# Twelve-sublayer decoder on eight cores: one program boundary removed, two small projections merged, TensorE's idle waits filled, expert roundings rearranged

## Chip, cores and metric

The kernel runs as one program on the 8 cores of a Trainium2 chip (two dies, cores 0 to 3 and 4 to 7). Each core has two of the 16 sequences and never talks to another core. The metric is the device time of the slowest core, in microseconds.

## The reference, cut to what matters

The residual stream `x` is (16, 128, 256). Twelve sublayers follow each other, four layers of attention, cross attention and feed forward, each as `x = x + f(layernorm(x))`. The change reaches the last four in their computation:

```python
# L2x: attention over the context with the normalised x as queries, scale 1/16, key mask
# L2f: 4 chunks of experts, top 1 of 8
# L3a:
state  = einsum('blh,hr->blr', x, Ws)          # 256 -> 32
action = einsum('blh,hr->blr', x, Wa)          # 256 -> 32
q      = einsum('bir,bjr->bij', state, action) / sqrt(32)
w      = softmax(where(causal, q, -inf))
out    = einsum('bij,bjh->bih', w, x) @ Wo.T + bo
# L3x: scores = einsum('bsd,bse->bde', q, ctx) / 16, softmax over axis 1, out = einsum('bde,bse->bsd', attn, ctx)
# L3f: 16 experts top 6 and a shared one, silu(g) * u, 25 chunks of 128 hidden features
```

All else (L0a to L2a) computes what it did.

## The kernel before

Every core keeps `x` (128 tokens by 2 sequences by 256) and the weights in SBUF. The sublayers run strictly one after the other; within one, the five engines run programs of their own that meet at semaphores. The order on every engine is written by hand. `SUBLAYERS` lists them: L0a, L0x, L0f, L1a, L1x, L1f, L2a, L2x, L2f, L3a, L3x, L3f, numbered k = 0 to 11.

**Parts.** `PARTS = (0, 3, 6, 9)` cuts the list into four blocks of engine programs. Each block ends on a barrier of all engines (shown as line L2961), after which SyncE clears the shared semaphores and a second part begins. Between sublayers of one part there is only the wait for `sublayer_done`.

**The norm between two sublayers.** VectorE adds the result to `x` (L1398 in L2f, L2617 in L2x and L3a, L2697 in L3x), takes the statistics (L212 or L231), GpSimd takes the inverse root (L251, in `invert_deviation`), VectorE scales (L267), TensorE transposes (L285), ScalarE copies the features out of PSUM (L294). TensorE has no work of its own from its last product to the transposes.

**`keep_clock(core, count)`** (L192) issues `count` products of the identity with itself, 128x128 in float32, two matmul instructions each, into an unused part of a PSUM bank. `STAY[k]` of them follow sublayer k, unless it is the last of its part; `WARM` of them stand ahead of the transposes in the first sublayer of a part. They read constants and wait for nothing.

**Float32r products.** The experts split each 128x768 chunk of weights into a high part (`ExpertWeights.round`, ScalarE, L383) and the rest (`ExpertWeights.rest`, GpSimd or VectorE, L390). L3a begins this for L3f: ScalarE rounds chunks 0 to 3 before it turns to its own norm, VectorE makes the rests of 0 to 2 after its norm, and GpSimd goes on with chunk 3 once L3f's `xn` is there. ScalarE's rounding of the selector (L373) opens L3x.

**L3a** (`token_attention`, `own`). For each sequence TensorE makes `state` and `action` (L2523, 32 columns of weights, 128 tokens moving, 16 instructions in all); ScalarE copies both to SBUF (L2559, L2560); then for each sequence scores (L2529) and values (L2532). VectorE adds the causal bias and takes the peak (L2600, L2603), ScalarE the exponential and the copy of the values (L2563, L2567), VectorE the division (L2606, L2609), TensorE the transpose (L2542), ScalarE its copy (L2570), TensorE the product with the values (L2547), VectorE the addition to `x` (L2617). L2x runs through the same function without the first stage. L3x multiplies at L2658 and L2664 with the softmax between.

Of the kernel before, what the change touches and what calls it, by code (L numbers as in the profile page):

```python
# [32 lines left out]
WARM = 2  # L33
STAY = (0, 12, 0, 12, 12, 0, 12, 6, 0, 6, 6, 0)
# [25 lines left out]
PARTS = (0, 3, 6, 9)  # L60
SEMS = 120
# [127 lines left out]
def keep_clock(core, count):  # L189

    for _ in range(count):
        core.nc.tensor.matmul(core.bank[1][:, D:D + P], core.ident, core.ident, start=True, stop=True)  # L192
# [61 lines left out]
def normalise(core, s, tokens=None, before_low=None):  # L254
# [22 lines left out]
    def tensor(pe):  # L277
        if n == 0:
            pe.wait_ge(core.const_loaded, 16)
        if n in PARTS:  # L280
            keep_clock(core, WARM)
# [822 lines left out]
def experts(core, name, E, top, kind, chunks, routed, exact_carve, **how):  # L1104
# [43 lines left out]
    @block.gpsimd  # L1148
    def _(pool):
        pool.wait_ge(s["xn_done"], B)  # L1150
        for i in range(AHEAD // 2 if name == "L0f" else AHEAD - 1, chunks):
            expert.rest(pool, nc.gpsimd, i)
# [142 lines left out]
def chosen_experts(core):  # L1295
# [33 lines left out]
    def _(pe):  # L1329
# [31 lines left out]
        share_tensor(pe)  # L1361
        pe.wait_ge(shareT_done, 1)
        pe.wait_ge(select_done, 1)
        for c in range(CH):
            if c == 2:
                pe.wait_ge(first_done, 2)
            nc.tensor.matmul(c_bank[c], select[:, c * P:(c + 1) * P], exact(shareT[:, :]), start=True, stop=True).then_inc(c_made, 1)
        for c in range(CH):
            last = down(c)
# [1106 lines left out]
def token_attention(core, name):  # L2476
# [14 lines left out]
    if own:  # L2491
        state, action, values = carve(B, P), carve(B, P), carve(B, D)
# [6 lines left out]
    keep_done, staged, staged_used = sem("keep_done"), sem("staged"), sem("staged_used")  # L2499
# [13 lines left out]
    def _(pe):  # L2513
        n_tensor(pe)
        pe.wait_ge(s["features_done"], B)
        if own:
            for b in range(B):
                if b == 0:
                    pe.wait_ge(core.weights_loaded[name], 16)

                for wn, bank in (("s", t_bank[b]), ("a", y_bank[b])):
                    for k in range(KD):
                        last = nc.tensor.matmul(bank[0:32, 0:P], w[wn][:, k * 32:(k + 1) * 32], core.xnT[:, k, b, :],  # L2523
                                                start=(k == 0), stop=(k == KD - 1))
                last.then_inc(sa_made, 1)
        for b in range(B):
            if own:
                pe.wait_ge(sa_done, b + 1)
                nc.tensor.matmul(s_bank[b][:, 0:P], state[0:32, b, :], action[0:32, b, :],  # L2529
                                 start=True, stop=True).then_inc(scores_made, 1)  # L2530
# [4 lines left out]
            else:  # L2535
# [3 lines left out]
                last.then_inc(scores_made, 1)  # L2539
        for b in range(B):  # L2540
# [439 lines left out]
```

## Time and profile before

| | |
|---|---|
| median of 3 runs | 630.85 us (628.35 to 632.83) |
| the profiled execution | 629.97 us |
| its span, slowest core (core 0) | 628.2 us |
| spans of the 8 cores | 621.7 to 628.2 us |
| busy on core 0 | PE 541.4 (86%), PEld 447.6, DVE 395.5 (63%), ACT 326.5, POOL 259.8 us |

The profiled execution's time is 1.77 us more than its span: what lies around the first and last instruction. Times of rows are us from the span's start. PE is TensorE's matmuls, PEld its weight loads, DVE VectorE, ACT ScalarE, POOL GpSimd, PEq TensorE's sequencer. A row of the timeline has its start, its length, engine, line, operation, what it writes and reads, the number of instructions merged into it, and in brackets the idle time before it with what ended it. A granted clock of 1.00 is 2.4 GHz, 0.50 is 1.2 GHz.

### The profile page before, as it was taken

The page shows a single profiled execution, that of the slowest core. Times are in us where ns is not written, and L with a number is a line of the kernel's source. Part 1 is how long each engine was busy: PE and PEld are TensorE (multiplying, and loading weights), DVE is VectorE, ACT ScalarE, POOL GpSimd, SP SyncE. Part 2 cuts the span into 40 slices and gives each one's busy share as a digit, 9 for nine tenths or more (in the row PEclk, how much of TensorE's full clock was granted, in tenths as well). Part 3 has the DMA queues.
Part 4 walks back from the last instruction along what each step waited for, and adds up shares of the span by engine and source line. Part 5 has one row for each costly group of instructions (what it writes and reads, how often), then busy time and mean ns, then how long its engine had stood idle before and what let it go on. Part 6 is the DMA issues. An engine that isn't in the chain of part 4 may idle for free. (4 is left out here: it accounts for less than half of the span.)

```text
span 628.2 us, 10514 instructions; the slowest of 8 cores (621.7 to 628.2 us)
## 1 busy us (share of the span) xinstructions
PE 541.4 (86%) x3680; PEld 447.6 (71%) x3680; DVE 395.5 (63%) x1043; ACT 326.5 (52%) x729; POOL 259.8 (41%) x233
## 2 busy tenths in 40 slices
PE   3999977898799789988969999869778888689997
PEld 2999974554699689984447888855445567469997
DVE  2578766899355356676876544237898845465554
ACT  4877733997664465533456664311233433336663
POOL 2556534011556254404695754203243311015884
PEclk9999997799899699999999998888779998579999
DMA  8970009200380660006000006605000039300000
GB/s 259 323 262 2 2 1 316 104 1 2 104 308 2 204 207 2 2 1 235 1 2 1 2 0 220 226 1 216 1 1 0 1 128 333 159 0 2 1 3 18
DMA packets 4084, 57.33 MB, mean 91 GB/s; under 512 B 576, under 2 KB 832, under 8 KB 1856
## 3 DMA queue, kind: packets, MB, share of 16 engines
q1 hardware_dynamic: 4032, 56.66, 26.5%
q8 instruction: 30, 0.49, 0.3%
q14 instruction: 22, 0.18, 0.1%
HBM read 56.40 MB, written 0.26 MB: 90 GB/s over the span
## 5 line engine op out<-in xcount | busy, mean ns | idle before, releaser
L390 POOL TENSOR_TENSOR exact_parts<-arena,exact_parts 128x768 fp32r<-128x768 f32 x36 | 66.5, 1849 | 31.0 <-PE bank L1205 23.7
L251 POOL TENSOR_TENSOR norm_sb<-norm_sb,half_sb 128x1 f32<-128x1 f32 x24 | 13.7, 580 | 92.5 <-DVE norm_sb L216 50.9
L383 ACT ACTIVATE exact_parts<-arena 128x768 fp32r<-128x768 f32 (+1 forms) x43 | 34.5, 823 | 30.3 <-PE bank L1205 24.9
L1170 PE MATMUL bank<-exact_parts 128*128 128x256 f32 x156 | 41.1, 285 | 0.0
L1171 PE MATMUL bank<-exact_parts 128*128 128x256 f32 x156 | 40.8, 283 | 0.0
L192 PE MATMUL bank<-const_sb 128*128 128x128 f32 x148 | 23.3, 320 | 15.5 <-PEq L2961 11.1
L1271 DVE TENSOR_TENSOR exact_parts<-bank,exact_parts 128x256 fp32r<-128x256 f32 x39 | 16.5, 424 | 30.9 <-ACT exact_parts L1231 30.8
L192 PEld LDWEIGHTS bank<-const_sb 128*128 128x128 f32 x148 | 22.9, 236 | 17.0 <-issue 11.8
L490 PE MATMUL bank<-exact_parts 128*128 128x256 f32 x96 | 26.6, 297 | 6.0 <-ACT exact_parts L589 6.0
L917 ACT ACTIVATE arena<-arena 128x256 f32<-128x256 f32 x64 | 29.0, 504 | 5.1 <-DVE arena L984 5.1
L1176 PE MATMUL bank<-exact_parts 128*128 128x256 f32 x156 | 31.4, 283 | 0.0
L2106 POOL TENSOR_TENSOR arena<-arena 128x1024 f32<-128x1024 f32 x8 | 15.2, 1900 | 36.1 <-DVE arena L2234 36.1
L1171 PEld LDWEIGHTS bank<-exact_parts 128*128 128x128 f32 x156 | 29.9, 192 | 0.0
L1170 PEld LDWEIGHTS bank<-exact_parts 128*128 128x128 f32 x156 | 29.9, 192 | 0.0
L456 POOL TENSOR_TENSOR exact_parts<-arena,exact_parts 128x512 fp32r<-128x512 f32 x16 | 23.4, 1466 | 11.2 <-ACT exact_parts L589 11.2
L1472 POOL TENSOR_TENSOR exact_parts<-arena,exact_parts 128x768 fp32r<-128x768 f32 x8 | 16.2, 2029 | 28.2 <-ACT exact_parts L1603 28.2
L2123 PE MATMUL bank<-arena,xn_features 128*128 128x512 f32 x48 | 27.1, 709 | 0.9 <-ACT xn_features L294 0.5
L849 PE MATMUL bank<-const_sb,arena 128*128 128x128 f32 x128 | 21.2, 296 | 6.6 <-ACT arena L910 5.5
L984 DVE CUSTOM_DVE_ANT_0 arena<-arena 128x256 f32<-128x256 f32 x64 | 26.7, 453 | 0.0
L491 PE MATMUL bank<-exact_parts 128*128 128x256 f32 x96 | 25.7, 288 | 0.0
L642 DVE TENSOR_TENSOR exact_parts<-arena,exact_parts 128x768 fp32r<-128x768 f32 x16 | 21.9, 1367 | 4.8 <-ACT exact_parts L589 4.8
L978 DVE TENSOR_TENSOR arena<-bank,arena 128x512 f32<-128x512 f32 x32 | 21.6, 678 | 4.7 <-PE bank L833 4.7
(404 smaller groups left out, 1845.1 us busy)
## 6 DMA issues: line engine op xcount, KB each, us to landing
arena<-in_w_L0a SPq DMA_DIRECT2D x7, 1280.0 KB, 22.5
arena<-in_w_L3late SPq DMA_DIRECT2D x1, 8064.0 KB, 27.7
arena<-in_w_L2a SPq DMA_DIRECT2D x1, 6800.0 KB, 24.8
arena<-in_w_L1a SPq DMA_DIRECT2D x1, 6280.0 KB, 23.0
arena<-in_w_L1x SPq DMA_DIRECT2D x1, 6272.0 KB, 22.6
arena<-in_w_L0f SPq DMA_DIRECT2D x1, 6088.0 KB, 23.4
arena<-in_w_L1f SPq DMA_DIRECT2D x1, 3608.0 KB, 13.8
arena<-in_w_L3f SPq DMA_DIRECT2D x1, 1552.0 KB, 14.1
```

The lines of the kernel that those rows point to most:

```text
L192: core.nc.tensor.matmul(core.bank[1][:, D:D + P], core.ident, core.ident, start=True, stop=True)
L383: self.nc.scalar.activation(exact(self.high[:, i % self.slots, :]), self.chunk(i), ACT.Copy).then_inc(self.high_done, 1)
L390: on.tensor_tensor(exact(self.low[:, i % self.low_slots, :]), self.chunk(i), self.high[:, i % self.slots, :], ALU.subtract).then_inc(self. ...
L456: nc.gpsimd.tensor_tensor(low(r, part), pairs[:, r, lo:hi], wh[:, r % SLOTS, lo:hi], ALU.subtract).then_inc(wl_vo_done, 1)
L490: nc.tensor.matmul(bank, wide(high(h // 2, part))[:, i, k, :], xh[:, k, :], start=(k == 0), stop=False)
L491: nc.tensor.matmul(bank, wide(high(h // 2, part))[:, i, k, :], xl[:, k, :], start=False, stop=False)
L917: last = nc.scalar.activation(probs[:, u % SM, half * D:(half + 1) * D], sm[:, u % SM, half * D:(half + 1) * D], ACT.Exp, bias=peak_neg[:, ...
L984: last = nc.vector.tensor_tensor_reduce(out=part, in0=part, in1=fill[:, half * D:(half + 1) * D], scale=1.0, scalar=3e38, op0=ALU.add, op1 ...
L1170: nc.tensor.matmul(banks[n], high[:, n * KD + k, :], xh[:, k, :], start=(k == 0), stop=False)
L1171: nc.tensor.matmul(banks[n], high[:, n * KD + k, :], xl[:, k, :], start=False, stop=False)
L1176: last = nc.tensor.matmul(banks[n], low[:, n * KD + k, :], xh[:, k, :], start=False, stop=(k == KD - 1))
L2123: last = nc.tensor.matmul(piece_bank(n)[:, :], xcur[:, k, i * P:(i + 1) * P], rhs[:, k, :], start=(k == 0), stop=(k == KD - 1))
```

## The change

- `PARTS` becomes (0, 3, 6): no boundary in front of L3a. `SEMS` becomes 125.
- `STAY` becomes (0, 12, 14, 12, 12, 14, 12, 10, 10, 10, 10, 0) and also holds behind the last sublayer of a part, ahead of its barrier; `WARM` becomes 3.
- `keep_clock` takes the bank it writes to, and is issued inside L2f (2 and 2), L2x and L3a (2 and 5) and L3x (7).
- L3a makes `state` and `action` of both sequences as one product with 64 columns of weights and 256 moving; the values of sequence 0 come before the scores, those of sequence 1 after both.
- ScalarE rounds chunks 0 and 1 in L3a and 2 and 3 at L3x's end; VectorE makes the rests of 0 and 1 in L3a, and GpSimd starts at 2 in L3f.

```diff
-WARM = 2
-STAY = (0, 12, 0, 12, 12, 0, 12, 6, 0, 6, 6, 0)
+WARM = 3
+STAY = (0, 12, 14, 12, 12, 14, 12, 10, 10, 10, 10, 0)
-PARTS = (0, 3, 6, 9)
-SEMS = 120
+PARTS = (0, 3, 6)
+SEMS = 125
@@ def keep_clock(core, bank, count)
-        core.nc.tensor.matmul(core.bank[1][:, D:D + P], core.ident, core.ident, start=True, stop=True)
+        core.nc.tensor.matmul(bank[:, D:D + P], core.ident, core.ident, start=True, stop=True)
@@ experts, gpsimd
-        for i in range(AHEAD // 2 if name == "L0f" else AHEAD - 1, chunks):
+        for i in range(AHEAD // 2, chunks):
             expert.rest(pool, nc.gpsimd, i)
@@ chosen_experts, tensor
         share_tensor(pe)
+        keep_clock(core, y_bank, 2)
         pe.wait_ge(shareT_done, 1)
...
+        keep_clock(core, y_bank, 2)
         for c in range(CH):
             last = down(c)
@@ token_attention
-        state, action, values = carve(B, P), carve(B, P), carve(B, D)
+        state, action, values = carve(B * P), carve(B * P), carve(B, D)
+    idle_bank = core.bank[2] if not own else core.bank[7]
@@ token_attention, tensor
         n_tensor(pe)
+        keep_clock(core, idle_bank, 2)
         pe.wait_ge(s["features_done"], B)
         if own:
-            for b in range(B):
-                if b == 0:
-                    pe.wait_ge(core.weights_loaded[name], 16)
-
-                for wn, bank in (("s", t_bank[b]), ("a", y_bank[b])):
-                    for k in range(KD):
-                        last = nc.tensor.matmul(bank[0:32, 0:P], w[wn][:, k * 32:(k + 1) * 32], core.xnT[:, k, b, :],
-                                                start=(k == 0), stop=(k == KD - 1))
-                last.then_inc(sa_made, 1)
-        for b in range(B):
-            if own:
-                pe.wait_ge(sa_done, b + 1)
-                nc.tensor.matmul(s_bank[b][:, 0:P], state[0:32, b, :], action[0:32, b, :],
-                                 start=True, stop=True).then_inc(scores_made, 1)
+            pe.wait_ge(core.weights_loaded[name], 16)
+            for k in range(KD):
+                last = nc.tensor.matmul(t_bank[0][0:64, 0:N], w["sa"][:, k * 64:(k + 1) * 64],
+                                        core.xnT[:, k, :, :].rearrange("p b t -> p (b t)"), start=(k == 0), stop=(k == KD - 1))
+            last.then_inc(sa_made, 1)
+
+            def make_values(b):
...
+            make_values(0)
+            pe.wait_ge(sa_done, 2)
+            for b in range(B):
+                nc.tensor.matmul(s_bank[b][:, 0:P], state[0:32, b * P:(b + 1) * P], action[0:32, b * P:(b + 1) * P],
+                                 start=True, stop=True).then_inc(scores_made, 1)
+            make_values(1)
...
+        keep_clock(core, idle_bank, 5)
@@ token_attention, scalar
-            for i in range(AHEAD):
+            for i in range(AHEAD // 2):
                 expert.round(act, i)
...
-            for b in range(B):
-                act.wait_ge(sa_made, b + 1)
-                nc.scalar.copy(state[0:32, b, :], t_bank[b][0:32, 0:P])
-                nc.scalar.copy(action[0:32, b, :], y_bank[b][0:32, 0:P]).then_inc(sa_done, 1)
+            act.wait_ge(sa_made, 1)
+            nc.scalar.copy(state[0:32, :], t_bank[0][0:32, 0:N]).then_inc(sa_done, 1)
+            nc.scalar.copy(action[0:32, :], t_bank[0][32:64, 0:N]).then_inc(sa_done, 1)
@@ token_attention, vector
-            for i in range(AHEAD - 1):
+            for i in range(AHEAD // 2):
                 expert.rest(dve, nc.vector, i)
@@ column_cross_attention, tensor, behind the scores
+        keep_clock(core, core.bank[0], 7)
@@ column_cross_attention, scalar, behind the exponentials
+        for i in range(AHEAD // 2, AHEAD):
+            expert.round(act, i)
@@ program, in_turn
-                if name == "tensor" and k + 1 < part[-1] + 1 and STAY[k]:
-                    keep_clock(core, STAY[k])
+                if name == "tensor":
+                    keep_clock(core, core.bank[1], STAY[k])
```

The host packs `Ws` and `Wa` side by side as `sa` in the weights of L3a.

## Rows read from the trace of the kernel before

**Rows 1.** The cores of the profiled execution: span, mean granted TensorE clock
```profile
core 0: 628.2 us, clock 0.935
...
core 7: 622.9 us, clock 0.947
```

**Rows 2.** By stretch: length, busy PE PEld DVE ACT POOL, granted clock, DMA
```profile
209.20:218.90 9.70, 9.39 (x40) 8.38 (x39) 3.74 (x12) 6.49 (x11) 3.65 (x3) 0.50 1.01 331
421.00:427.40 6.40, 5.93 (x9) 2.43 (x10) 1.47 (x3) 0.77 (x2) 0.00 (x0) 0.50 0.42 145
538.00:554.00 16.00, 14.17 (x47) 10.38 (x48) 7.29 (x23) 6.44 (x18) 0.00 (x0) 0.50 0.22 92
566.00:624.00 58.00, 57.51 (x478) 57.24 (x479) 32.55 (x90) 33.79 (x74) 39.90 (x22) 1.00 0.01 2
```

**Rows 3.** Timeline, core 0, the boundary in front of L3a (start us, us)
```profile
536.02 1.07 POOL L251 TENSOR_TENSOR norm_sb<-norm_sb,half_sb 128x1 f32<-128x1 f32 x2 [2.62 <-DVE norm_sb L242]
...
537.93 1.20 PE L192 MATMUL bank<-const_sb 128*128 128x128 f32 x4 [3.70 <-PEq L2961]
...
537.97 3.04 ACT L383 ACTIVATE exact_parts<-arena 128x768 fp32r<-128x768 f32 x4 [5.37 <-PEq L2961]
...
538.00 0.73 DVE L267 TENSOR_SCALAR arena<-x_tokens,norm_sb 128x256 f32<-128x256 f32 x2 [1.92 <-PEq L2961]
```

**Rows 4.** Timeline, core 0, the boundary in front of L1a and L1a's start
```profile
206.81 1.05 POOL L251 TENSOR_TENSOR norm_sb<-norm_sb,half_sb 128x1 f32<-128x1 f32 x2 [6.52 <-DVE norm_sb L242]
...
208.71 0.74 PE L192 MATMUL bank<-const_sb 128*128 128x128 f32 x4 [3.70 <-PEq L2961]
...
213.95 0.21 ACT L1619 ACTIVATE arena<-arena 128x16 f32<-128x16 f32 x1 [1.57 <-DVE arena L1670]
...
216.72 1.22 PE L1549 MATMUL bank<-arena,const_sb 128*128 128x256 f32 x2
```

**Rows 5.** Timeline, core 0, inside L3a
```profile
541.60 3.62 PE L2523 MATMUL bank<-xn_features,arena 128*32 128x128 f32 x16 [1.63 <-ACT xn_features L294]
...
545.15 0.79 PE L2529 MATMUL bank<-arena 32*128 32x128 f32 x2
...
545.87 2.08 PE L2532 MATMUL bank<-arena,xn_features 128*128 128x256 f32 x4
...
547.99 0.37 ACT L2567 COPY arena<-bank 128x256 f32<-128x256 f32 x1 [0.99 <-PE bank L2532]
...
553.85 0.43 DVE L2617 TENSOR_TENSOR x_tokens<-bank,x_tokens 128x256 f32<-128x256 f32 x1
```

**Rows 6.** Timeline, core 0, L2a and L2x: TensorE at the full clock, then falling
```profile
505.32 1.99 PE L2175 MATMUL bank<-arena 128*128 128x256 f32 x8
...
511.81 2.84 PE L192 MATMUL bank<-const_sb 128*128 128x128 f32 x24
...
519.36 1.74 PE L2547 MATMUL bank<-ctx_tokens,arena 128*128 128x256 f32 x4
...
520.89 2.62 PE L192 MATMUL bank<-const_sb 128*128 128x128 f32 x12
```

**Rows 7.** Timeline, core 7, L2f's end and L3a
```profile
532.51 0.76 DVE L1398 TENSOR_TENSOR x_tokens<-bank,x_tokens 128x256 f32<-128x256 f32 x2 [1.52 <-PE bank L1354]
...
544.85 0.48 PE L2529 MATMUL bank<-arena 32*128 32x128 f32 x2
...
549.06 0.42 DVE L2617 TENSOR_TENSOR x_tokens<-bank,x_tokens 128x256 f32<-128x256 f32 x1
```

**Rows 8.** Timeline, core 0, L2a's first products
```profile
422.00 6.49 PE L2123 MATMUL bank<-arena,xn_features 128*128 128x512 f32 x8 [0.47 <-ACT xn_features L294]
...
425.89 0.69 DVE L2245 TENSOR_TENSOR arena<-bank,arena 128x512 f32<-128x512 f32 x1 [5.02 <-PE bank L2123]
```

**Rows 9.** Timeline, core 0, L3x
```profile
559.63 2.80 PE L2664 MATMUL bank<-arena,ctx_features 128*128 128x256 f32 x8 [2.03 <-DVE arena L2693]
...
562.47 0.42 DVE L2697 TENSOR_TENSOR x_tokens<-bank,x_tokens 128x256 f32<-128x256 f32 x1 [0.38 <-PE bank L2664]
```

More of the change, by code:

```diff
@@ L186, in exact, with keep_clock @@
     return a.bitcast(F32R)
-def keep_clock(core, count):
+def keep_clock(core, bank, count):
     for _ in range(count):
-        core.nc.tensor.matmul(core.bank[1][:, D:D + P], core.ident, core.ident, start=True, stop=True)
+        core.nc.tensor.matmul(bank[:, D:D + P], core.ident, core.ident, start=True, stop=True)
 def norm_of(core, n, b):
@@ L280, in tensor @@
         if n in PARTS:
-            keep_clock(core, WARM)
+            keep_clock(core, core.bank[1], WARM)
         for b in range(B):
@@ L2498, in token_attention @@
         expert = core.expert_weights["L3f"]
-    keep_done, staged, staged_used = sem("keep_done"), sem("staged"), sem("staged_used")
+    keep_done = sem("keep_done")
+    idle_bank = core.bank[2] if not own else core.bank[7]
     sa_made, sa_done, v_made, v_done = sem("sa_made"), sem("sa_done"), sem("v_made"), sem("v_done")
@@ L2534, in _ @@
                 last.then_inc(v_made, 1)
-            else:
+            make_values(0)
[4 more added lines that the diff above has]
+            make_values(1)
+        else:
+            for b in range(B):
                 for k in range(KD):
@@ L2892, in arrays_of @@
         "b_down": on_top(back(g["B_down"], g["sB_down"])), "select": twice(selector(9, 72, 8))})
+    both = np.concatenate([rows(i[f"L3_attn_W{n}"]).reshape(P, KD, 32) for n in "sa"], 2).reshape(P, -1)
     out["w_L3a"] = pack("L3a", {
-        "s": rows(i["L3_attn_Ws"]), "a": rows(i["L3_attn_Wa"]), "o": rows(T(i["L3_attn_Wo"])), "bo": spread(i["L3_attn_bo"])})
+        "sa": both, "o": rows(T(i["L3_attn_Wo"])), "bo": spread(i["L3_attn_bo"])})
     return out
```

## The prediction, made before the changed kernel was run

> **What bounds the kernel now.** I first read the spans and clocks of all cores [rows 1]. The slowest core is core 0, 628.2 us at a mean clock of 0.935; core 7 does the same work in 622.9 us at 0.947. So the cores differ by when their clock falls, and a change that touches the clock must be costed on the slow core and on an ordinary one. I then read busy time and granted clock by stretch [rows 2]. In L3f (566 to 624) TensorE is busy for 57.51 of 58.00 us at clock 1.00: nothing there can shrink, and whatever is gained ahead of it arrives at the end whole. Three stretches run at 0.50, which is 1.2 GHz: 9.7 us at L1a's start, 6.4 us at L2a's start, 16.0 us that are the whole of L3a. Each lies right behind a program boundary, where TensorE had been idle for 3.70 us [rows 3, 4]. That is where this change works. In L3a the timeline shows a single chain from engine to engine in which TensorE is busy for 14.17 of 16.00 us, so matmul time at half the clock is on the path [rows 2, 5].
>
> **The price of a fill.** Twelve of them (24 instructions) took 2.84 us at the full clock, 0.24 us each; six (12 instructions) took 2.62 us at half, 0.44 us each [rows 6].
>
> **The boundary in front of L3a, removed.** GpSimd ended the second inverse root at 536.02 + 1.07 = 537.09; VectorE scaled from 538.00 only, behind the barrier [rows 3]. Without it the scaling of sequence 0 starts behind the first root (about 536.6) and that of sequence 1 at 537.1, ends at 537.55. ScalarE's four roundings, 3.04 us from 537.97, end at 541.0 and then let the features through, which TensorE takes at 541.60 [rows 3, 5]. Two roundings now start when `x` is ready, about 535.1, and end at 536.7, ahead of the transposes. From the end of the scaling, transposes (0.35), a copy (0.35) and hand-overs give features at about 538.4; two fills (0.48) behind the transposes just fit there. Price of that cover if it fails: 0.1 us. TensorE starts L3a's products at 538.5 in place of 541.60: 3.1 us.
>
> **L3a at the full clock.** Between the sublayers STAY[8] puts ten fills (2.4 us) into the wait from 534.2 to 537.0, so TensorE isn't idle there; L2f ran at 1.00 ahead of it. I take it that the clock holds. The merged product is four instructions with 256 columns moving. Eight such took 1.99 us at the full clock [rows 6], so four take 1.0 us; the 16 instructions before took 3.62 us [rows 5]. Then values of sequence 0 (1.0 us, to 540.5) beside two ScalarE copies of 0.37 us, a price taken from the 128x256 copy [rows 5]; a 32-partition copy from other partitions isn't shown, its bounds are 0.25 (the old 128-column copies) and 0.5 us each, and TensorE's values hide most of it. Scores of both sequences end at 541.05. From there I use core 7, whose L3a ran its second half at the full clock: from the end of scores 1 (544.85 + 0.48 = 545.33) to the last addition (549.06) were 3.7 us [rows 7]. Since scores 1 now come right behind scores 0, VectorE's peak and ScalarE's copy of values 0 delay the second exponential by some 0.6 us more. So the last addition starts at 541.05 + 3.7 + 0.6 = 545.3, against 553.85 [rows 5]: **8.5 us** on core 0, boundary included. The five fills behind the scores end at about 543.2, after the first division (542.5) and before the second (543.9); TensorE works sequence 0's product only behind both transposes, so this costs nothing. Bounds: 9.4 us if the 0.6 isn't paid and the copies cost 0.25, 7.3 us if every fill and copy lies on the path. On core 7, which took 549.06 - 532.51 = 16.55 us for what took core 0 19.6, the same sum leaves about 5.5 us.
>
> **The boundaries that stay.** Fourteen fills take 3.3 us. In front of L1a they start at 205.0 and end at 208.35, while GpSimd, now last, ends at 206.81 + 1.05 = 207.86 [rows 4]. The barrier then waits for TensorE: a **new wait of 0.5 us at each of two boundaries**, with every engine's first work of L1a and L2a queued behind it. In return TensorE is idle for under 1 us and the clock should stay up. L1a's first work is a chain: small products, VectorE, ScalarE at 213.95, its logarithm, TensorE at 216.72 to 217.94, all while the matmuls took twice their time [rows 4]. Transposes save 0.3 us, the 14 small products 1.2, the gate sums ScalarE's turn by 1.6 in all, the pair at 216.72 another 0.6: 2.2 to 2.7 us by 219, I take 2.3, so **1.8 us** net. In L2a the first four of eight products ran from 422.00 to VectorE's first use at 425.89 [rows 8]; at the full clock half of that, 1.7 to 1.9 us, and 0.3 for the transposes: 2.0, net **1.5 us**. Bounds: gains 1.0 to 2.7 and 0.8 to 2.1 net; at worst the clock falls all the same and each boundary costs its 0.5. The third WARM fill (0.24 us) at the start lies ahead of weights that aren't there yet; behind the boundaries it delays sequence 0's transposes by up to 0.2 us, and sequence 1's, which decide, by nothing.
>
> **L2x, L2f, L3x.** In L2x TensorE waits for the softmax and its clock falls during the last products: four instructions in 1.74 us, where 1.0 is due [rows 6]. Two and five fills go where it waits; **0.5 us** gained, bounds 0 and 0.8. In L2f two and two fills (0.48 us each) fit the waits for the shares and the first rounding; 0.1 us lost, bounds 0 and 0.4. In L3x eight instructions took 2.80 us, the last at half clock, and `x` was added at 562.47 [rows 9]; seven fills (1.7 us) cover the softmax wait of 2.03 us, **0.8 us** gained. Against it, ten fills for six behind L2x, L3a and L3x last 2.4 us where the first transposes or products are due after some 2.1: 0.2 us lost at L3x's start, 0.1 at L3f's.
>
> **Roundings.** Chunks 2 and 3 on ScalarE at L3x's end: 1.6 us from about 560, in a wait that lasts to 564.98 on the old clock, free; uncovered they would cost 1.6 us. GpSimd's extra rest (1.8 us) comes first in L3f, is needed by the third chunk only, and TensorE spends 4 us before that, free; uncovered 1.8 us. VectorE's three rests in L3a were hidden behind TensorE; two of them end at 540.4, ahead of the scores.
>
> **The sum on core 0.** 8.5 + 1.8 + 1.5 + 0.5 + 0.8 - 0.1 - 0.2 - 0.1 = 12.7 us. The span goes from 628.2 to 615.5 us, the profiled execution's time (629.97) to 617.3. It stands 0.9 us below the median of the runs, so the median goes to **618 us**. Core 7: its L3x showed no fall, so 5.5 + 1.8 + 1.5 + 0.2 = 9.0, to 613.9; the slow core remains the slowest.
>
> **A page against this change.** All eight cores run dense matmuls in L3f at clock 1.00 [rows 2]. The Trainium skill, "TensorE: Matmul & The Clock Gate", section "Seeing it yourself", describes a peak-current limit that lowers a whole die's clock once three of its cores run dense matmuls. By it, denser TensorE work on all cores would slow the rest; the trace of before doesn't agree, as L3f is as dense as work gets and keeps its clock.
>
> **The rivals.**
> 1. The slow core's luck moves. Cores 0 and 7 differ by 5.3 us through falls that aren't all in the filled places. If a core takes its falls in L1f or L2a and gains only core 7's 9.0 us, the slowest ends at 619.2 and the median at 621.8. For it: the phases shift with every edit. Chance 0.17.
> 2. The fills don't hold the clock, in L3a or behind the barriers. Then L3a keeps the boundary's and the merged product's share only: products at 539, merged one 1.75, values 1.75, scores, values, five fills at 0.44, last addition near 549.5, 4.4 us gained; both boundaries cost 0.5; the rest nothing. 3.4 us in all, median 627.5. Against it: in front of L2x twelve fills were issued at the full clock and L2x began at it [rows 6]. Chance 0.08.
> 3. Slower: fills meet a clock that is already down. Each then takes 0.44 us. Fourteen ahead of a barrier end 6.2 us after the last product where GpSimd needs 2.9: 3.3 us lost twice; ten between sublayers take 4.4 us where 3.0 are free: 1.4 lost four times; L3x's seven 1.1. That is 13.3 us against the 4.4 of L3a: 9 us slower, 640. It decides once the clock is down at the end of L0f, L1f and L2f, which run at 1.00 today. Chance 0.02.
> 4. More TensorE work costs the die some clock elsewhere. The cores' spans price this: 0.012 of mean clock went with 5.3 us [rows 1]. That much lost again gives 623.3. Chance 0.05. (The limit on the page of the Trainium skill named above would be such a cost.)
> 5. The change is right but a chain it didn't touch (ScalarE's or VectorE's in L3a and L1a) takes half of the gain: 624.5 to 626. Chance 0.03.
>
> **How the numbers follow.** The forecast has 0.65. The range holds it with the bounds of its terms: all gains at their upper end are 2.9 us more, and the slow core may find 3 of the 5.3 us that part it from core 7, 612; with rivals 1 and 4 and the lower ends of L3a and the boundaries, 624. What a measurement of this kernel can tell from no change is about 1%, 6.3 us. Below 624.5: 0.65 + 0.17 + 0.05 = 0.87, and 0.01 of rival 5; within 1%: rival 2 and most of 5, 0.10; slower 0.02.
>
> **What would show it.** The stretch of L3a (last L2f addition to last L3a addition) near 11 us at clock 1.00; one row of four matmuls of 64 columns near 1.0 us; clock 1.00 behind both barriers, which lift some 0.5 us later after GpSimd's roots; VectorE's first use in L2a within 2.2 us of its first product; L3f unchanged. The prediction is wrong if the clock shows 0.50 in L3a or L1a, if fills overlap the time at which transposes are due by over 0.5 us, or if L3f waits for a rounded chunk.

## The result, and the profile after

Over 22 executions each, the changed kernel has a median of 627.27 us (618.4 to 659.27) and the kernel before 631.3 us. The ratio of the compared executions is 0.9877, 95% interval [0.985, 0.9904]: 1.2% faster. On the 630.85 us of the runs shown before, that is 623.1 us, against 618 predicted with a range of 612 to 624. Executions more than 1.5% above the fastest of their own kernel are left out of every ratio here, so a median of all executions can lie far from its ratio. Six of the 22 executions lie in the predicted range, the other 16 above it.

The times of the changed kernel fall into two groups with nothing between: six of 618.4 to 619.7 us, and the others from 625.7 us up. The cores of the profiled execution (626.84 us, one of the second group) show both; each row is a core's span and its mean granted TensorE clock, to be held against [rows 1].

```profile
core 0: 618.8 us, clock 0.961
core 1: 613.9 us, clock 0.969
core 2: 625.1 us, clock 0.932
core 3: 624.3 us, clock 0.929
core 4: 614.0 us, clock 0.966
core 5: 616.6 us, clock 0.966
core 6: 614.3 us, clock 0.963
core 7: 615.6 us, clock 0.969
```

Six cores end by 618.8 us; cores 2 and 3, neighbours, end 6 to 11 us later at a lower clock. The line of slices of the page, which is of core 2, says where (each digit is a slice of 15.6 us):

```profile
PEclk9999997899999999999989999788778887799999
```

From the 26th slice to the 35th it stands at 7 and 8. Windows on core 2 give the mean and, where no fall lies inside, the level; core 1 shows the same stretch undisturbed; the columns are those of [rows 2].

```profile
392.00:546.00 154.00, 140.97 (x736) 102.51 (x735) 96.28 (x220) 46.83 (x98) 37.10 (x30) 0.78 0.32 108
418.00:424.00 6.00, 4.66 (x23) 3.20 (x22) 0.83 (x3) 0.66 (x2) 0.18 (x1) 0.81 0.01 4
```
```profile
390.00:546.00 156.00, 132.44 (x808) 98.53 (x809) 104.58 (x253) 56.63 (x120) 38.32 (x32) 0.97 0.30 107
```

On cores 2 and 3 alone, the clock is granted at 0.81 from 388 to 547 us, with four falls to 0.50 of 3.4 us each in between. To see what the change itself did, I take cores without that stretch. The time from the last addition to `x` of one sublayer to that of the next, in us, read off VectorE's rows:

| | L1a | L1x | L1f | L2a | L2x | L2f | L3a | L3x | L3f | span |
|---|---|---|---|---|---|---|---|---|---|---|
| before, core 0 | 77.5 | 98.3 | 35.6 | 95.3 | 9.2 | 13.4 | 19.3 | 8.6 | 62.8 | 628.2 |
| before, core 1 | 77.1 | 98.9 | 34.0 | 94.7 | 9.6 | 14.7 | 16.2 | 8.1 | 62.7 | 622.6 |
| after, core 0 | 75.8 | 99.9 | 38.8 | 92.3 | 9.2 | 14.7 | 11.4 | 8.1 | 64.1 | 618.8 |
| after, core 1 | 75.7 | 98.9 | 34.0 | 91.5 | 9.2 | 14.7 | 11.4 | 8.1 | 64.2 | 613.9 |
| after, core 2 (at 0.81) | 75.7 | 98.9 | 37.2 | 98.1 | 10.0 | 15.4 | 12.0 | 8.1 | 62.8 | 625.1 |

The stretches of core 1 that answer to [rows 2]: the starts of L1a and L2a, then L2f's middle, L3a, and L3f's start and bulk.

```profile
209.00:219.00 10.00, 7.12 (x55) 6.59 (x55) 4.68 (x10) 7.90 (x14) 5.05 (x5) 1.00 1.10 371
412.00:419.00 7.00, 5.62 (x38) 4.46 (x38) 2.21 (x10) 0.66 (x2) 1.05 (x2) 1.00 0.20 47
517.50:521.00 3.50, 3.50 (x19) 3.50 (x18) 1.89 (x14) 1.24 (x4) 0.00 (x0) 0.52 0.86 295
526.30:537.70 11.40, 10.47 (x67) 8.30 (x66) 7.33 (x26) 5.09 (x14) 1.10 (x2) 1.00 0.38 129
551.90:555.30 3.40, 3.40 (x19) 3.40 (x17) 1.85 (x12) 2.59 (x6) 1.15 (x1) 0.51 0.00 0
560.00:612.00 52.00, 50.08 (x416) 49.70 (x414) 28.06 (x68) 28.37 (x62) 37.13 (x20) 1.00 0.01 1
```

L1a's and L2a's starts and all of L3a now stand at 1.00 where they stood at 0.50. In two places TensorE is busy for the whole window and still stands at about half. The first was there before, too (L2f took 14.7 us on core 1). The second is new: seven of the eight cores kept their clock in L3f's start before (core 3 did not, and its L3f took 65.7 us), and the row below is that place on core 1 of the kernel before. L3f's bulk is at 1.00, as before.

```profile
562.00:565.40 3.40, 3.40 (x31) 3.40 (x30) 1.84 (x12) 2.80 (x6) 0.00 (x0) 1.00 0.01 2
```

L3a of the changed kernel, timeline of core 1, TensorE's rows and those that they wait for; these answer to [rows 3] and [rows 5].

```profile
528.70 1.10 POOL L251 TENSOR_TENSOR norm_sb<-norm_sb,half_sb 128x1 f32<-128x1 f32 x2 [2.61 <-DVE norm_sb L242]
529.35 0.90 DVE L267 TENSOR_SCALAR arena<-x_tokens,norm_sb 128x256 f32<-128x256 f32 x2 [0.60 <-POOL norm_sb L251]
529.91 0.83 PE L285 MATMUL bank<-const_sb,arena 128*128 128x128 f32 x4 [0.78 <-DVE arena L267]
...
531.22 1.08 PE L2523 MATMUL bank<-xn_features,arena 128*64 128x256 f32 x4
...
532.33 0.36 ACT L2564 COPY arena<-bank 32x256 f32<-32x256 f32 x1 [1.17 <-PE bank L2523]
532.72 0.36 ACT L2565 COPY arena<-bank 32x256 f32<-32x256 f32 x1
...
533.29 0.71 PE L2536 MATMUL bank<-arena 32*128 32x128 f32 x4
...
534.89 1.28 PE L192 MATMUL bank<-const_sb 128*128 128x128 f32 x10
535.05 0.29 DVE L2614 TENSOR_SCALAR arena<-arena 128x128 f32<-128x128 f32 x1
...
536.01 0.51 PE L2548 MATMUL bank<-const_sb,arena 128*128 128x128 f32 x2
...
538.66 0.42 DVE L2622 TENSOR_TENSOR x_tokens<-bank,x_tokens 128x256 f32<-128x256 f32 x1
```

VectorE scales 0.65 us behind the start of the roots, the two rows overlapping, where a barrier stood between them. The merged product takes 1.08 us. Near the end, the division of sequence 0 is done at 535.05 + 0.29 = 535.34, and its transpose starts at 536.01 only: the five fills from 534.89 to 536.17 are in its way.

The boundary in front of L2a, core 1, which stays (as in [rows 4] for L1a):

```profile
411.37 3.29 PE L192 MATMUL bank<-const_sb 128*128 128x128 f32 x28
...
413.33 1.05 POOL L251 TENSOR_TENSOR norm_sb<-norm_sb,half_sb 128x1 f32<-128x1 f32 x2 [9.92 <-DVE norm_sb L242]
...
415.45 0.91 PE L192 MATMUL bank<-const_sb 128*128 128x128 f32 x6 [0.79 <-PEq L2970]
415.52 0.73 DVE L267 TENSOR_SCALAR arena<-x_tokens,norm_sb 128x256 f32<-128x256 f32 x2 [2.14 <-PEq L2970]
...
417.38 2.84 PE L2125 MATMUL bank<-arena,xn_features 128*128 128x512 f32 x6 [0.59 <-ACT xn_features L294]
...
419.48 0.69 DVE L2247 TENSOR_TENSOR arena<-bank,arena 128x512 f32<-128x512 f32 x1 [3.13 <-PE bank L2125]
```

The fills end at 414.66, GpSimd at 414.38: TensorE is now last, by 0.28 us, and stands idle for 0.79 us instead of 3.70. VectorE's first use comes 419.48 - 417.38 = 2.10 us behind the first product, against 3.89 in [rows 8]. All 16 first products of L2a on core 1, before and after (the second row holds the six above):

```profile
419.43 9.14 PE L2123 MATMUL bank<-arena,xn_features 128*128 128x512 f32 x16 [0.47 <-ACT xn_features L294]
```
```profile
417.38 7.13 PE L2125 MATMUL bank<-arena,xn_features 128*128 128x512 f32 x16 [0.59 <-ACT xn_features L294]
```

Last, L2f and L3f where the clock falls, TensorE of core 1. The last narrow products (moving 8 or 16 columns) stand ahead of the first pair of products that takes 0.63 us for 0.40. The first row below lies ahead of L2f's fall: TensorE is busy for 2.89 of its 3.40 us, with waits of up to 0.35 us at the transposes and none over 0.1 us behind them.

```profile
514.30:517.70 3.40, 2.89 (x22) 2.55 (x23) 1.91 (x7) 0.81 (x3) 0.36 (x1) 0.99 0.85 303
```
```profile
516.54 0.59 PE L338 MATMUL bank<-exact_parts 128*128 128x8 f32 x4
...
518.72 0.63 PE L1338 MATMUL bank<-exact_parts 128*128 128x256 f32 x2
...
550.75 0.59 PE L338 MATMUL bank<-exact_parts 128*128 128x16 f32 x4
...
553.00 0.63 PE L1176 MATMUL bank<-exact_parts 128*128 128x256 f32 x2
```

### The profile page after: what moved, and what is told of

Its sections match the earlier page's. It is cut to its first block and busy times, and to the rows that moved or that the text cites. A ratio compares the mean times of both kernels' runs of the same rounds, so it can differ in the third digit from the quotient of the medians.

```text
span 625.1 us, 10769 instructions; the slowest of 8 cores (613.9 to 625.1 us)
## 1 busy us (share of the span) xinstructions
PE 556.4 (89%) x3820; PEld 461.1 (74%) x3820; DVE 395.1 (63%) x1042; ACT 326.3 (52%) x727; POOL 261.2 (42%) x234
## 5 line engine op out<-in xcount | busy, mean ns | idle before, releaser
L390 POOL TENSOR_TENSOR exact_parts<-arena,exact_parts 128x768 fp32r<-128x768 f32 x37 | 68.3, 1849 | 28.0 <-PE bank L1205 20.6
L192 PE MATMUL bank<-const_sb 128*128 128x128 f32 x300 | 40.5, 292 | 6.3 <-DMA const_sb<-in_const 4.7
L192 PEld LDWEIGHTS bank<-const_sb 128*128 128x128 f32 x300 | 39.2, 207 | 7.2 <-DMA const_sb<-in_const 4.7
L2125 PE MATMUL bank<-arena,xn_features 128*128 128x512 f32 x48 | 28.5, 741 | 3.1 <-DVE arena L2247 2.6
L1474 POOL TENSOR_TENSOR exact_parts<-arena,exact_parts 128x768 fp32r<-128x768 f32 x8 | 16.2, 2027 | 27.9 <-ACT exact_parts L1605 27.9
L849 PEld LDWEIGHTS bank<-const_sb,arena 128*128 128x128 f32 x128 | 14.4, 148 | 13.9 <-ACT arena L917 9.4
```

The lines of the kernel that those rows point to most:

```text
L192: core.nc.tensor.matmul(bank[:, D:D + P], core.ident, core.ident, start=True, stop=True)
L390: on.tensor_tensor(exact(self.low[:, i % self.low_slots, :]), self.chunk(i), self.high[:, i % self.slots, :], ALU.subtract).then_inc(self. ...
L849: last = nc.tensor.transpose(t_bank[u % 2][:, kh * D + qh * P:kh * D + (qh + 1) * P], probs[:, u % SM, qh * D + kh * P:qh * D + (kh + 1) * ...
L2125: last = nc.tensor.matmul(piece_bank(n)[:, :], xcur[:, k, i * P:(i + 1) * P], rhs[:, k, :], start=(k == 0), stop=(k == KD - 1))
```

## The experiments

The changed kernel again and eleven variants ran, in three sessions on three chips, each beside the kernel before on the same chip (medians of before 630.4, 630.07 and 632.37 us). A "pair" below is two neighbouring cores (0 and 1, 2 and 3, 4 and 5, 6 and 7) at 0.81 for a long stretch; stage times are of cores without it. I count a pair where one core's mean clock is under 0.9335 and its neighbour's under 0.9375. The kernel before has a lower mean clock anyway, so this leans towards counting too many for it. The mean span of all cores outside a pair, over all executions, fell from 624.4 us before to 615.4 with the change; it is given below where it says more than the ratio, which mixes executions with and without a pair.

### The changed kernel again

No edit; it ran in the second session beside four others.

> The changed kernel itself, beside its variants on one chip. In its profiled run cores 2 and 3 had a granted clock of 0.81 from 400 to 546 us and ended 9 us after the others. Theory: such a stretch comes to a pair of cores in some executions of every kernel, and cores without it end at 612 to 619 us; the time is 619 where no pair has it and 625 to 628 where one has. Rival: the denser TensorE work of the change brings it; then it is seen here in over half of the executions and in e7 in more than in the kernel before (1 of 11).

Ratio 0.9903 [0.9861, 0.9945], median 625.49 us; stages as after. A pair in 9 of 11 executions, so its frequency is not that of one session or chip. Without a pair the time is 619.6 and 619.7 us, with one 624.6 us and up, as the theory has it. The rival's two conditions are met as well: over half of the executions here, and all 8 with the end fills alone (below) against 5 of 22 of the kernel before in the same session. So the 0.81 stretch comes to both kernels, and to the changed one far more often.

### Without the fills in front of the boundaries that stay

```
-WARM = 3
-STAY = (0, 12, 14, 12, 12, 14, 12, 10, 10, 10, 10, 0)
+WARM = 2
+STAY = (0, 12, 0, 12, 12, 0, 12, 10, 10, 10, 10, 0)
```

> The changed kernel without the fills behind L0f and L1f (ahead of the two barriers that stay) and with WARM at 2. Stages are measured on cores at undisturbed clock, from one sublayer's last addition to x to the next one's. Theory: these fills keep the clock at 1.00 behind the barriers; then without them L1a goes back from 75.7 to about 77.2 us and L2a from about 92 to 94.8, and the whole is some 4 us slower than the changed kernel, all other stages as in the changed kernel. Rival: L2a's gain came from elsewhere (the phase of its later clock falls), then only L1a moves and the whole loses 1.5 us. A second rival, that the barrier pays for its fills (my own 0.5 us each): then the roots of GpSimd to VectorE's scaling shortens by 0.5 us here.

Ratio 0.9914 [0.9889, 0.9939]. L1a is back at 77.1 to 78.2 us and L2a at 94.7 to 95.2 on most cores (92.3 to 93.2 on the others); spans 617.5 to 622.0 us, where the changed kernel's six quiet cores took 613.9 to 618.8. So these fills bring the 1.4 us in L1a and, on most cores, the 3.2 us in L2a; outside pairs the mean span is 619.9 us against 615.4. The barrier pays less for them than 0.5 us: from GpSimd's last root to VectorE's scaling in front of L2a it is 0.92 us here and 1.14 with the fills (rows above). The ratio is hardly worse than the changed kernel's own 0.9877 and 0.9903, as a pair came in only 3 of 7 executions; counts this small cannot tell 3 of 7 from 25 of 33.

### The boundary in front of L3a kept, all else changed

```
-PARTS = (0, 3, 6)
+PARTS = (0, 3, 6, 9)
```

> The changed kernel with the boundary in front of L3a put back (a barrier, with ten fills ahead of it), everything else as changed. Theory: what L3a gained (19.3 or 16.2 down to 11.4 us) is mostly the clock and the merged product; the barrier itself costs only the wait of VectorE and ScalarE for it, 1.0 to 1.4 us, so L3a takes 12.4 to 12.8 us and the whole is 1.0 to 1.4 us slower than the changed kernel. Rival: the boundary is what makes the clock fall, fills or not; then L3a returns to 15 us or more and its clock shows 0.50 for over 5 us.

Ratio 0.9927 [0.9882, 0.9973]. L3a takes 13.0 us, 1.6 more than without the boundary; L3f takes 62.8, 1.4 less. The sum L2x to L3f of core 1 is 9.2 + 14.6 + 13.0 + 8.1 + 62.8 = 107.7 against 107.6. Removing the boundary is worth its 1.6 us on the spot, and some 0.1 or 0.2 at the end, where I expected the whole 1.0 to 1.4. On all eight cores the clock no longer falls in L3f's start, though no fill was added there and the narrow products are the same. Core 1 in that place:

```profile
553.50:557.50 4.00, 3.90 (x32) 3.77 (x33) 2.08 (x9) 1.96 (x4) 3.62 (x2) 1.00 0.02 4
```

TensorE and GpSimd at the kept boundary (core 1):

```profile
529.30 2.40 PE L192 MATMUL bank<-const_sb 128*128 128x128 f32 x20
...
531.26 1.07 POOL L251 TENSOR_TENSOR norm_sb<-norm_sb,half_sb 128x1 f32<-128x1 f32 x2 [2.61 <-DVE norm_sb L242]
533.17 0.91 PE L192 MATMUL bank<-const_sb 128*128 128x128 f32 x6 [1.48 <-PEq L2970]
...
533.25 0.73 DVE L267 TENSOR_SCALAR arena<-x_tokens,norm_sb 128x256 f32<-128x256 f32 x2 [1.94 <-PEq L2970]
...
535.39 1.08 PE L2523 MATMUL bank<-xn_features,arena 128*64 128x256 f32 x4 [0.42 <-ACT xn_features L294]
```

Ten fills leave 1.48 us of idle time where 3.70 stood, and the clock holds across the boundary (1.08 us for the merged product): the clock does not need the boundary's removal, the fills are enough. Whether the removal alone would hold it, no run shows.

### Without the fills inside sublayers

```
-STAY = (0, 12, 14, 12, 12, 14, 12, 10, 10, 10, 10, 0)
+STAY = (0, 12, 14, 12, 12, 14, 12, 6, 10, 6, 6, 0)
...
-        keep_clock(core, idle_bank, 2)
-        keep_clock(core, idle_bank, 5)
-        keep_clock(core, core.bank[0], 7)
-        keep_clock(core, y_bank, 2)      (twice, in L2f)
```

> The changed kernel without the fills inside L2f, L2x, L3a and L3x and with 6 for 10 behind L2x, L3a and L3x. Theory: the fills inside decide where the clock falls in L2x to L3f, which after the change is in L2f's and L3f's first products (L2f 14.7, L3f 64.1 us); without them a fall sits in L2x or L3a, which costs 0.4 to 3 us there, and L3f may escape (62.8). Sum over L2x to L3f within 1 us of the changed kernel's 107.5. Rival: the fills inside are what holds L3a at full clock; then L3a takes 14 us or more and the whole is over 2 us slower.

Ratio 0.994 [0.9903, 0.9976], a pair in all 7 executions. L2x to L3f sum to 107.3 to 107.7 us on quiet cores, against 107.6: these fills bring nothing. L3a takes 11.0 us without them and L3f 62.8, but L3x takes 9.2 to 9.5 on most cores. There the clock falls in L3x instead of L3f; on one quiet core (7) it falls in L3f for longer, 65.7 us, and not in L2f, 13.3. In L3a (core 2) TensorE turns sequence 0 as soon as it is divided:

```profile
534.30 1.13 PE L2526 MATMUL bank<-arena,xn_features 128*128 128x256 f32 x4
535.78 0.33 PE L2544 MATMUL bank<-const_sb,arena 128*128 128x128 f32 x1 [0.35 <-DVE arena L2610]
```

The 0.4 us between 11.0 and 11.4 are the price of L3a's seven fills, of which five stood in front of that transpose.

### The two small projections not merged

```
+            for b in range(B):
+                for at, bank in ((0, t_bank[b]), (32, y_bank[b])):
+                    for k in range(KD):
+                        last = nc.tensor.matmul(bank[0:32, 0:P], w["sa"][:, k * 64 + at:k * 64 + at + 32], core.xnT[:, k, b, :],
+                                                start=(k == 0), stop=(k == KD - 1))
+                last.then_inc(sa_made, 1)
```

> The changed kernel with state and action made as before, 16 instructions of 32 columns of weights and 128 moving in place of 4 of 64 and 256, and four copies in place of two; the same order of values and scores. Theory: at full clock 16 such instructions take about half of 3.6 us, 1.8, against 1.08 for the merged ones, and the copies start at sequence 0, so L3a loses 0.6 to 1.0 us and nothing else moves. Rival: the merged product is hidden behind VectorE's two rests, which end at about the scores: then L3a loses under 0.2 us. Other rival: longer small products let the clock fall in L3a: then over 2 us.

Ratio 0.9841 [0.9803, 0.9879]. L3a takes 12.2 us, so the merged product is worth 0.8. The 16 products, which took 3.62 us at half the clock [rows 5], take 1.93 at the full one:

```profile
531.78 1.93 PE L2525 MATMUL bank<-xn_features,arena 128*32 128x128 f32 x16
```

That nothing else moves did not hold: L3f's fall is gone on five of the eight cores (62.7 us), whose L2x to L3f sum to 107.0 us, 0.5 less than in the changed kernel. The ratio is good because a pair came in 1 of 6 executions only; the mean span outside pairs is 614.9 us, near the changed kernel's. I have no reason for either.

### Fills behind the router's narrow products

```
+            if n in (8, 11) and b == 0:            # behind the transposes
+                keep_clock(core, core.bank[5], 1)
...
+            if s["n"] in (8, 11):                  # behind each four narrow products
+                keep_clock(self.core, self.core.bank[5], 1)
```

> The changed kernel with three more fills around the router's narrow products (8 and 16 columns moving) in L2f and L3f: one between the two sequences' transposes, one behind each sequence's first router products. In the changed kernel the clock falls to 0.50 for 3.4 us some 4.6 us after L2x's and L3x's end, right behind these products, on nearly every core; with the fall L3f takes 64.1 us, without it 62.8, and L2f 14.7 against 13.4. Theory: TensorE's light work there, narrow products and short waits, is what lets the clock fall, and the fills hold it: both stages give back 1.3 us less 0.3 to 0.6 for the fills, so 1.4 to 2.0 us faster than the changed kernel. Rival: the fall isn't set by this stretch and only moves; then L2f and L3f each lose the fills' 0.3 to 0.6 us.

Ratio 0.9825 [0.9795, 0.9855]. It stands on three executions, all without a pair (617.5 to 619.0 us), while the 0.9903 of the changed kernel, run beside it, holds five with one; the medians of all executions are 627.88 and 625.49 us. Outside pairs the gain is plain: a mean span of 613.1 us against 615.0 for the changed kernel beside it, and the four such cores of the profiled execution end at 610.3 to 612.4. L2f takes 13.5 us for 14.7 and L3f 62.9 to 63.0 for 64.2. The two windows on core 1 that fell to half are now these:

```profile
517.50:521.00 3.50, 3.50 (x29) 3.33 (x29) 2.11 (x15) 1.68 (x6) 0.00 (x0) 1.00 0.94 295
...
550.50:555.00 4.50, 4.50 (x39) 4.45 (x38) 2.63 (x15) 3.20 (x6) 1.65 (x1) 1.00 0.00 0
```

A row of its timeline shows the edit: one fill stands behind each sequence's four narrow products, and one more, in the wait of 0.35 us, between the transposes of the two sequences.

```profile
516.10 0.47 PE L192 MATMUL bank<-const_sb 128*128 128x128 f32 x2
```

Three fills in this stretch keep the clock in L2f and L3f, where fills in idle waits elsewhere had only moved the falls. Which of the three does it is not separated: two stand among products of 8 or 16 columns, and one fills a wait. Nor are narrow products enough for a fall: without a fill here the clock held in L3f's start on all eight cores with the boundary kept, on five with the unmerged products and on seven of the kernel before. So what runs ahead has a part.

### The expert roundings as before

```
-            for i in range(AHEAD // 2):
+            for i in range(AHEAD):
                 expert.round(act, i)
...
-            for i in range(AHEAD // 2):
+            for i in range(AHEAD - 1):
                 expert.rest(dve, nc.vector, i)
```

> The changed kernel with the roundings as before: ScalarE rounds four chunks ahead of L3a's norm, VectorE makes three rests in L3a, GpSimd starts at the third in L3f. Theory: ScalarE's four end 3.2 us after x is ready, 0.5 to 0.8 us after the transposes, so L3a loses 0.5 to 0.8 us; VectorE's third rest (0.9 us) ends after the scores in the shorter L3a and adds up to another 0.9 to the peak: L3a 12.0 to 13.0 us against 11.4. Rival: both are hidden as they were before; L3a within 0.2 us.

L3a takes 11.5 us, 0.1 more, L3f the same 64.1: the moved roundings are nearly hidden in either place. A pair came in all 11 executions, so its ratio of 0.9963 [0.9948, 0.9979] says nothing about roundings.

### The fills in front of the boundaries alone, on the kernel before

```
-STAY = (0, 12, 0, 12, 12, 0, 12, 6, 0, 6, 6, 0)
+STAY = (0, 12, 14, 12, 12, 14, 12, 6, 0, 6, 6, 0)
```

(and `WARM = 3`)

> The kernel before with nothing but WARM at 3 and 14 fills behind L0f and L1f. Theory: these alone bring L1a from 77.1 to 75.7 us and L2a from 94.8 to about 92, as leaving them out took the same away: 4.3 us faster than before, L3a still 16.2 to 19.3. Rival: the gain in L2a needs the rest of the change; then 1.5 us.

Ratio 1.005 [1.0025, 1.0074]: slower, although L1a (75.7) and L2a (91.5 to 92.2) show their whole gain and quiet cores end at 616.8 to 621.9 us. A pair in all 8 executions. Here the pair of the profiled execution ended last:

```profile
core 4: 616.8 us, clock 0.966
...
core 6: 627.9 us, clock 0.916
core 7: 629.6 us, clock 0.909
```

L3a stays at 16.0 to 16.3 us, as before.

### Only one of the two groups of fills in front of a boundary

```
+STAY = (0, 12, 14, 12, 12, 0, 12, 10, 10, 10, 10, 0)     (first kernel)
+STAY = (0, 12, 0, 12, 12, 14, 12, 10, 10, 10, 10, 0)     (second kernel)
```

> The changed kernel without the 14 fills behind L1f (in front of the boundary before L2a); those behind L0f stay. If the stretch at granted clock 0.81 comes from how dense TensorE's work is just where it begins (it began at 390 to 430 us, which is L1f's end and the boundary), it goes nearly away here, to about 1 execution in 6, as in the kernel before. If it comes from the fill behind L0f as well, or from the whole load, it stays in half of the executions or more. On undisturbed cores L2a should take 94.7 us for 91.5, or less where its clock holds without fills, L1a stays at 75.7; spans 615 to 622 us. Median 623 by the first theory, 626 by the second.

> The changed kernel without the 14 fills behind L0f; those behind L1f stay. If the 0.81 stretch belongs to the place where it begins, it stays here in two executions of three as in the changed kernel; if the fill behind L0f has a part in it (it begins 200 us later), it becomes rarer. On undisturbed cores L1a takes 77.1 us in place of 75.7 and L2a stays at 91.5. Median 627 by the first, 624 by the second.

Without L1f's: 0.9883 [0.9811, 0.9955], L2a 92.5 to 95.0 us on the six quiet cores, a pair in 4 of 6 executions. On one of them (core 2) the clock fell neither in L2f (13.3 us) nor in L3f (62.7), without any fill at the router. Without L0f's: 0.9899 [0.9803, 0.9995], L1a 77.5 to 78.2, a pair in 6 of 7. So the 0.81 stretch needs neither group; the theory that it hangs on the density right where it begins falls.

### The best edits together

The router's fills as in that run (one behind each four narrow products), and the two and five fills in L3a for the state attention taken out; in the second kernel also STAY[5] = 0.

```
+        if not own:
+            keep_clock(core, idle_bank, 2)
...
+        if not own:
+            keep_clock(core, idle_bank, 5)
```

> The changed kernel with one fill behind each router sequence's eight narrow products of L2f and L3f and one behind each half of transposes (the best of the earlier runs), and without the two and five fills inside L3a. L2f 13.5 us, L3a 11.0, L3f 62.9: undisturbed cores 609 to 612 us, 0.4 under the run with L3a's fills, if the two act apart. If L3a's fills hold a clock that L3x or L3f needs, L3x or L3a shows a stretch at 0.50 and the 0.4 us are lost again. The executions with a pair of cores at 0.81 end 8 to 10 us later and are as frequent as in the changed kernel; median 620 to 626.

> As the run before it, and also without the 14 fills behind L1f. If these bring the 0.81 stretch, it becomes rare here, and the median falls to the undisturbed spans, 612 to 616 us, although L2a takes up to 3 us longer. If they don't, the median is that of the run before it or up to 3 us above it.

The first: 0.9877 [0.9804, 0.995], L3a 11.0, L3f 63.0, L2f 13.5 on four of the six cores without a pair and 14.9 on two (1 and 4), whose clock fell there in spite of the router's fills; spans of the six 610.2 to 615.4 us, a pair in 7 of 8 executions. L3a keeps its clock without its own fills (core 2):

```profile
525.00:535.00 10.00, 7.94 (x44) 5.31 (x43) 6.95 (x26) 5.02 (x14) 1.10 (x2) 1.00 0.49 172
```

The second: 0.9876 [0.978, 0.9973], L2a 92.5 to 95.2, a pair in 6 of 7 executions. Both edits do in their stages what they should on most cores, and neither time shows it, since a pair decides nearly every execution.

**The pairs, counted.** Executions with at least one pair: before 11 of 44; changed 25 of 33; no fills in front of the boundaries 3 of 7; only one group of them 16 of 20 (three kernels); end fills alone on the kernel before 8 of 8; boundary kept 5 of 6; no inner fills 7 of 7; old roundings 11 of 11; router fills 7 of 10, with L3a's out 7 of 8; not merged 1 of 6. The contrasts that such counts can carry are changed against before, and end fills alone (8 of 8) against before in the same session (5 of 22): the end fills make pairs frequent on the kernel before. In the ten profiled executions with a pair, 13 pairs in all, each pair stood at 0.81 for 158 to 161 us, once, wherever it began: from 422 to 427 us (L2a) in nine, 387 or 388 (L1f) in two, 172 or 174 (L0f) in two.

**The spans outside pairs.** Means in us: before 624.4 (624.0, 624.3 and 625.0 by session); end fills alone 618.9; changed 615.4; no fills in front of the boundaries 619.9; boundary kept 615.0; no inner fills 615.3; not merged 614.9; old roundings 615.0; router fills 613.1, with L3a's out 613.5.

## Why the prediction was right or wrong

**The time.** 623.1 us lies in the range, and the direction holds, but that number is in part luck. It stands between two groups, and no execution took it: six ended at 618.4 to 619.7 us, near the forecast of 618, and 16 at 625.7 us and above. The likeliest case did not come whole: it asked for 12.7 us and got 7.7. In the stages that the sum speaks of, core 0 gained 1.7 + 3.0 + 0 - 1.3 + 7.9 + 0.5 - 1.3 = 10.5 us of the 12.7, and core 1 1.4 + 3.2 + 0.4 + 0 + 4.8 + 0 - 1.5 = 8.3 (9.0 were said of core 7). The first failed step below explains that part, and the second why still less was measured.

**The step that failed: "L2x, L2f, L3x" and "L3f unchanged".** I took each fall of the clock as local, so that a fill in the wait ahead of it would end it, and took L3f as untouchable. On core 0, L2f took 1.3 us more and L3f 1.3 more, where I had 0.1 lost in each. L3x gave 0.5 (forecast 0.8 less 0.2), L2x nothing on core 0 and 0.4 on core 1 (forecast 0.5). The run without inner fills shows that they mostly choose whether L3x or L3f has the fall. The router's fills show a place where it can be stopped; that the narrow products alone cause it is not shown, as they stood with the clock at 1.00 on the kernel before and with the boundary kept. I had read L3f only from 566 us on [rows 2], behind its router.

**The step that failed: "A page against this change", as priced.** I gave "more TensorE work costs the die some clock elsewhere" 0.05 and 623.3 us. That the result is 623.1 is chance, not this price. It came, in another form: on a pair of cores, in 16 of 22 executions. Core 2 against core 1 prices it: 3.2 us in L1f, 6.6 in L2a, 2.1 in L2x to L3a, less 1.4 in L3f, whose fall it doesn't have; 11.2 us in the spans. Where no pair was there, the executions ended at 618.4 to 619.7 us, where I had 618. The compared time is a mixture of the two groups. My evidence against it was L3f at 1.00 on all cores, but that was one core of one execution, and the level came mostly in other stages, most often from L2a into L3f. The Trainium skill, "TensorE: Matmul & The Clock Gate", section "Seeing it yourself", gives 13/16 for its peak-current limit, which is the 0.81 of the rows; of its scope, a whole die once three cores are dense, the rows show less, two neighbours while the other two cores of their die stand at 1.00 (in one profiled execution all four cores of die 0 had it). That the 0.81 here is this limit is argued from the level, not shown.

**L3a, right but for the scores and the fills.** 19.3 to 11.4 us on core 0 is 7.9 (forecast 8.5), 16.2 to 11.4 on core 1 is 4.8 (5.5 on core 7), all at 1.00. (The table counts from end to end of the additions; the prediction's 19.6 and 16.55 us start earlier.) Products start 531.22 - 527.69 = 3.5 us behind the end of L2f's last addition, as forecast (538.5 from 535.0). From there to the last addition it is 7.4 us for 6.8: the scores end 0.2 later, as two copies of 0.36 us follow each other, and the fills that should cost nothing cost 0.4. Of core 1's 4.8 us the boundary is 1.6 and the merged product 0.8; the rest, 2.4, is the clock with the moved roundings (0.1) and less the fills (0.4). That these shares simply add is argued.

**The boundaries that stay, L1a right, L2a mis-sized.** The clock held, and the barriers lift later, by 0.2 to 0.3 us and not by 0.5. L1a gained 1.4 to 1.7 for 1.8. L2a gained 3.0 to 3.2 for 1.5: I counted up to VectorE's first use. But TensorE is the bound for all 16 first products, which took 9.14 us on core 1 before and 7.13 after, so the second half of them counted as well: 2.0 us there, 0.4 ahead of them, and 0.8 in the rest of L2a, which I didn't take apart.

**Luck of the slowest core.** The first rival has its part: core 0's L1f took 38.8 us for 35.6 and its L1x 99.9 for 98.3, stages that the change doesn't touch. Its L0x and L0f, which the change doesn't touch either, took 71.0 and 38.2 us for 73.5 and 39.3. So the 9.4 us that its span gained are its 10.5 less 4.8 and plus 3.6 of luck (0.1 is rounding), and it is the slowest of the quiet cores. I had priced this rival at 3.8 us; the six executions of 618.4 to 619.7 us say that it cost under 2. The second and third rivals (fills that don't hold the clock, fills at half clock) did not occur.

## What to carry to other kernels

Filling an idle wait may only move a fall of TensorE's clock to a later stage: the fills inside the sublayers left the sum of five of them at 107.6 us. Judge a fill by the sum of all stages to the end, not by the stage it stands in, and try one also among very narrow products with short waits. On eight cores, read the spans and clocks of all cores before you believe a gain in one core's stages: the end fills alone gained 4 to 5 us in two stages, and the kernel was 0.5% slower, with a pair at 0.81 in each of its 8 executions. A fill placed in a wait that can end early is in the way of what the wait is for.

## What the runs showed of the hardware

- A third level of the granted clock, 0.81, on two neighbouring cores at a time (several pairs in some executions). It lasted 158 to 161 us for each of the 13 pairs in the profiled executions, wherever it began, and was worth 11.2 us to the pair whose rows are shown; 11 of 44 executions before, 25 of 33 with the change. What sets it off is open: the end fills made it frequent on the kernel before, but the unmerged kernel, which has them too, had it once in six.
- While a pair stood at 0.81 it still fell to 0.50 in places, four times for 3.4 us on core 2 of the changed kernel.
- The clock of core 1 went to half in L2f after TensorE had been busy for 2.89 us from 514.3 to 517.7, idle for at most 0.35 us at a time; four transposes and products that move 8 columns stood there. With three fills of 128 columns in that stretch it stayed at 1.00 on the four quiet cores of that run, and still fell on two of six quiet cores in another.
- 16 products with 32 columns of weights and 128 moving took 1.93 us at the full clock, 4 with 64 and 256 took 1.08.
